# A graph-attention kernel: three more columns of rows moved off GpSimd's indirect DMAs, to SyncE and ScalarE

## The edit

ScalarE fetches source columns 187 and 188 row by row (256 DMAs), 12 ahead of each group of edges and 3 behind each ReLU of a node unit. Column 9 is stored row by row, 40 rows by SyncE and 88 by ScalarE. The indices of the single rows are loaded from DRAM as a flat list by six DMAs and multiplied by the row's bytes there. ScalarE's stores are spread in smaller portions (12, 19, 2 and 5 in each group of the last part). In the loop of edge groups the last part's exponential stands ahead of the edges' square root.

```diff
+    FETCHED = 2
+    FETCHED0 = SINGLE0 - FETCHED
+    SHARED_COL = STORED + ASTORED
+    SHARED = 40
+    POOL0 = SHARED_COL + 1
...
+        def load_single(engine, src_of, dst_of, done):
+            def part(at, of, p0, p1, n, e, step):
+                engine.dma_start(single_idx[0:1, at:at + (p1 - p0) * n].rearrange("a (p c) -> a p c", c=n),
+                                 bass.AP(tensor=of.tensor, offset=of.offset + e, ap=[[0, 1], [step, p1 - p0], [1, n]]),
+                                 allow_slow_non_contiguous=True).then_inc(done, 16)
...
 SyncE:
-            sp.wait_ge(s_single_idx, 48)
+            sp.wait_ge(s_far, 2)
...
-            sp.wait_ge(s_row, 1)
+            sp.wait_ge(s_row, FIRST3[1 + (POOL0 - 1) // N3[0]])
...
+            for e0 in range(AT_SHARED, AT_SHARED + SHARED, STORED_AT_ONCE):
+                e1 = min(e0 + STORED_AT_ONCE, AT_SHARED + SHARED)
+                _, nodes = nc.values_load_multi_w_load_instructions(...)
+                for p, v in enumerate(nodes, e0 - AT_SHARED):
+                    sp.dma_start(out_bytes[ds(v, ROW_BYTES)], base[p:p + 1, SHARED_COL, :].bitcast(u8), bounds_check="skip_entire_dma"
+                                 ).then_inc(s_single_scat, 16)
 GpSimd:
-                    if j == SHORT_COL or side == 0 and j >= SINGLE0:
+                    if j == SHORT_COL or side == 0 and j >= FETCHED0:
                         continue
 ScalarE:
+            load_single(act, src, dst, s_single_idx)
...
-            act.wait_ge(s_far, 4)
-            act.dma_start(src_single[...], src_far[...]).then_inc(s_single_idx, 16)      # two of these
-            act.wait_ge(s_single_idx, 32)
-            act.dma_start(single_idx[:], src_single.rearrange("(a p) w -> a (p w)", a=1)).then_inc(s_single_idx, 16)
...
+            def rows_fetched():
+                act.wait_ge(s_far, 2)
+                for e0 in range(0, EP * FETCHED, AT_ONCE):
+                    e1 = min(e0 + AT_ONCE, EP * FETCHED)
+                    _, nodes = nc.values_load_multi_w_load_instructions(...)
+                    for e, v in enumerate(nodes, e0):
+                        p, j = e // FETCHED, FETCHED0 + e % FETCHED
+                        act.dma_start(ends[p:p + 1, 0, j, :].bitcast(u8), x_bytes[ds(v, ROW_BYTES)]).then_inc(s_fetched, 16)
+                        yield
...
+                fetch_some(12 if g < NG - 3 else EP * FETCHED)
+                if t is not None:
+                    third_exp(t)
                 act.wait_ge(s_evar, g + 1)
                 nc.scalar.activation(stde[:, 0:2 * n], vare[:, 0:2 * n], ACT.Sqrt, ...).then_inc(s_estd, 1)
...
-                if t is not None:
-                    third_exp(t)
                 edge_relu(g, 0)
...
-                    node_relu(m)
+                    node_relu(m, 3)
...
+            store_some(32)
...
-                third_exp(t, stored)
-                next(stored, None)
-                third_rows(t)
+                third_exp(t, 12)
+                store_some(19)
+                third_rows(t, (2, 5))
 VectorE:
-            dve.wait_ge(s_src[1], 16 * IDX_DMAS[1])
+            dve.wait_ge(s_single_idx, 16 * SINGLE_DMAS)
             V.memset(ends[:, :, SHORT_COL, :], 0.0).then_inc(s_far, 1)
-            V.tensor_scalar(src_far[...], ...).then_inc(s_far, 1)                        # three of these
+            V.tensor_scalar(single_idx[:], single_idx[:], float(ROW_BYTES), None, ALU.mult).then_inc(s_far, 1)
...
+                if c0 + n > FETCHED0:
+                    dve.wait_ge(s_fetched, 16 * EP * FETCHED)
```

More of the change, by code:

```diff
@@ L23, in gnn_kernel @@
     EP = 128
+    EA = 112
     C = -(-E // EP)
@@ L27, in gnn_kernel @@
     COL0 = (0, CA)
+    SHORT = E - EP * (C - 1)
+    SHORT_COL = CA
     EDGE0 = (0, EP * CA)
@@ L30, in gnn_kernel @@
     CB = COLS[1]
-    SHORT = E - EP * (C - 1)
-    SHORT_COL = CA
-    EA = 112
     EARLY = 4
@@ L37, in gnn_kernel @@
     SINGLE0 = C - SINGLE
+    FETCHED = 2
+    FETCHED0 = SINGLE0 - FETCHED
     AT_ONCE = 32
+    AT_FETCHED = 2 * SHORT + EP * SINGLE
     STORED = 6
@@ L45, in gnn_kernel @@
     ASTORED_AT_ONCE = 32
-    POOL0 = STORED + ASTORED
+    SHARED_COL = STORED + ASTORED
+    SHARED = 40
+    POOL0 = SHARED_COL + 1
+    AT_SHORT = EP * STORED
+    AT_SHARED = AT_SHORT + SHORT
+    AT_ACT = AT_SHARED + EP
+    STORE_ROWS = AT_ACT + EP * ASTORED
     assert C % G == 0 and CA % G == 0 and 0 < SHORT < EP and EARLY <= G
@@ L181, in gnn_kernel @@
         scat_idx = sb("scat_idx", [EP, C], i32)
-        single_idx = sb("single_idx", [1, 2 * SHORT + EP * SINGLE], i32)
-        src_far = sb("src_far", [EP, 2 + SINGLE], i32)
+        single_idx = sb("single_idx", [1, AT_FETCHED + EP * FETCHED], i32)
         scat_far = sb("scat_far", [EP, POOL0 + 1], i32)
@@ L220, in gnn_kernel @@
         sqm = sb("sqm", [PN, MN, F])
-        store_idx = sqm[0:1].rearrange("p n f -> p (n f)")[:, 0:EP * POOL0 + SHORT].bitcast(i32)
+        store_idx = sqm[0:1].rearrange("p n f -> p (n f)")[:, 0:STORE_ROWS].bitcast(i32)
         varm = sb("varm", [PN, MN])
@@ L329, in gnn_kernel @@
         dst_sorted = nc.dram_tensor("dst_sorted", [EP * C, 1], i32, kind="Internal").ap()
-        src_single = nc.dram_tensor("src_single", [2 * SHORT + EP * SINGLE, 1], i32, kind="Internal").ap()
-        scat_rows = nc.dram_tensor("scat_rows", [EP * POOL0 + SHORT, 1], i32, kind="Internal").ap()
+        scat_rows = nc.dram_tensor("scat_rows", [STORE_ROWS, 1], i32, kind="Internal").ap()
         attr_sorted = nc.dram_tensor("attr_sorted", [EP * C, HF], fp32, kind="Internal").ap()
@@ L462, in gnn_kernel @@
         s_fixs = sem("s_fixs")
-        s_fixed = sem("s_fixed")
+        s_fetched = sem("s_fetched")
         def biased(which):
@@ L472, in gathered @@
             early = EARLY if g == 0 else 0
-            single = SINGLE if g == NG - 1 else 0
+            single = max(0, c0 + n - max(c0, FETCHED0))
             short = 2 if g == GA else 0
@@ L489, in load_attr @@
                                          ap=[[step * HF, p1 - p0], [1, COLS[k] * HF]])).then_inc(done, 16)
+        SINGLE_DMAS = 6
+        def load_single(engine, src_of, dst_of, done):
[3 more added lines that the diff above has]
+                                 allow_slow_non_contiguous=True).then_inc(done, 16)
+            part(0, src_of, 0, SHORT, 1, EDGE0[1], CB)
+            part(SHORT, dst_of, 0, SHORT, 1, EDGE0[1], CB)
+            last = EDGE0[1] + CB - SINGLE
+            part(2 * SHORT, src_of, 0, SHORT, SINGLE, last, CB)
+            part(2 * SHORT + SHORT * SINGLE, src_of, SHORT, EP, SINGLE, last + SHORT * CB - 1, CB - 1)
+            last -= FETCHED
+            part(AT_FETCHED, src_of, 0, SHORT, FETCHED, last, CB)
+            part(AT_FETCHED + SHORT * FETCHED, src_of, SHORT, EP, FETCHED, last + SHORT * CB - 1, CB - 1)
         EXT_DMAS = 8
@@ L557, in _ @@
                 for e, v in enumerate(nodes, e0):
-                    p, side = e // 2, e % 2
+                    p, side = e % SHORT, e // SHORT
                     sp.dma_start(ends[p:p + 1, side, SHORT_COL, :].bitcast(u8), x_bytes[ds(v, ROW_BYTES)]).then_inc(s_short, 16)
@@ L582, in _ @@
                                  ).then_inc(s_single_scat, 16)
+            for e0 in range(AT_SHARED, AT_SHARED + SHARED, STORED_AT_ONCE):
+                e1 = min(e0 + STORED_AT_ONCE, AT_SHARED + SHARED)
+                _, nodes = nc.values_load_multi_w_load_instructions(
+                    store_idx[:, e0:e1], engines=[mybir.EngineType.SP], min_val=0,
+                    max_val=(N - 1) * ROW_BYTES, skip_runtime_bounds_check_because="a DMA to NOWHERE is skipped")
+                for p, v in enumerate(nodes, e0 - AT_SHARED):
+                    sp.dma_start(out_bytes[ds(v, ROW_BYTES)], base[p:p + 1, SHARED_COL, :].bitcast(u8), bounds_check="skip_entire_dma"
+                                 ).then_inc(s_single_scat, 16)
             sp.wait_ge(s_row, FIRST3[T0[1]] + 1)
@@ L586, in _ @@
                 _, nodes = nc.values_load_multi_w_load_instructions(
-                    store_idx[:, EP * POOL0 + e0:EP * POOL0 + e1], engines=[mybir.EngineType.SP], min_val=0,
+                    store_idx[:, AT_SHORT + e0:AT_SHORT + e1], engines=[mybir.EngineType.SP], min_val=0,
                     max_val=(N - 1) * ROW_BYTES, skip_runtime_bounds_check_because="a DMA to NOWHERE is skipped")
@@ L591, in _ @@
                                  ).then_inc(s_single_scat, 16)
-            sp.wait_ge(s_single_scat, 16 * (EP * STORED + SHORT))
+            sp.wait_ge(s_single_scat, 16 * (EP * STORED + SHARED + SHORT))
         @block.gpsimd
@@ L641, in _ @@
                     load_attr(nc.gpsimd, k, attr_sorted, s_reload)
+                pool.wait_ge(s_single_idx, 16 * SINGLE_DMAS)
+                load_single(nc.gpsimd, src_sorted, dst_sorted, s_reload)
                 load_ext(nc.gpsimd, dst_sorted, s_reload)
@@ L705, in _ @@
```

(78 more changed lines are left out.)

## The program it belongs to

```python
h = relu(layernorm(x))                       # 100000 x 32
en = (h @ W2s + b2s).reshape(n, 2, 32)[src]  # one source row for each edge
ev = (h @ W2d + b2d).reshape(n, 2, 32)[dst]  # one target row for each edge
e = sum(leaky_relu(en + ev, 0.2) * attn, -1, keepdims=True)
alpha = softmax of e over the edges with the same dst
msg = softmax(en * edge_attr * alpha, -1)
g_sum = segment_sum(msg, dst).sum(heads)
out = x + (h + g_sum) @ W1 + b1
```

## Baseline

| | |
|---|---|
| time, median of 3 (range) | 727.58 us (727.12 to 727.62) |
| profiled execution: time, span | 727.16 us, 725.5 us |
| GpSimd (POOL) busy | 547.1 us, 75% |
| VectorE (DVE) busy | 494.6 us, 68% |
| TensorE (PE) busy | 306.9 us, 42% |
| ScalarE (ACT) busy | 182.8 us, 25% |
| single-row DMAs issued by SyncE | 976 gathers, 808 stores |
| single-row DMAs issued by ScalarE | 384 stores |
| granted TensorE clock, mean | 0.695 |

### Profiler output for the unedited kernel

One profiled execution on the slowest core, in us unless ns is written; L12 is line 12 of the kernel. 1 busy time (PEld: TensorE's weight loads), 2 busy tenths in 40 slices (PEclk: granted clock), 3 DMA queues, 4 the chain that ended last, 5 costly groups with the idle time before them and its releaser, 6 DMA issues.

```text
span 725.5 us, 10314 instructions
## 1 busy us (share of the span) xinstructions
PE 306.9 (42%) x1873; PEld 248.8 (34%) x1873; DVE 494.6 (68%) x798; ACT 182.8 (25%) x278; POOL 547.1 (75%) x577
## 2 busy tenths in 40 slices
PE   0055258649543738383837271545112111113720
PEld 0055247448433636363626251433011111112610
DVE  6844588898968787878787574474875666766540
ACT  1212132232315242424242322132112121131110
POOL 6777777777777777777777777777777777777776
PEclk9986569789766978687969695767555555555555
DMA  5996552342314141414131211100000000000000
GB/s 81 280 185 106 129 131 67 76 126 45 97 14 126 16 126 15 127 15 126 16 98 15 70 18 38 15 13 8 9 9 10 14 14 12 13 13 13 14 13 11
DMA packets 28259, 42.17 MB, mean 58 GB/s; under 512 B 15419, under 2 KB 24686, under 8 KB 24938
## 3 DMA queue, kind: packets, MB, share of 16 engines
q10 hardware_dynamic: 5465, 22.80, 10.6%
q0 software_dynamic: 18272, 8.83, 8.6%
q1 hardware_dynamic: 4457, 9.88, 6.6%
HBM read 26.06 MB, written 16.04 MB: 58 GB/s over the span
## 4 chain that ended last, share of the span: by engine, by line
POOL 75%; issue 24%; DMA 0%; POOLq 0%
POOL ends L605 50%; POOL out_dram L664 25%; DMA src_idx<-in_src_dram 0%; POOLq L688 0%; POOLq L617 0%; POOLq L618 0%; POOLq L659 0%; POOLq L661 0%; POOLq L679 0%; POOLq L653 0%
## 5 line engine op out<-in xcount | busy, mean ns | idle before, releaser
L605 POOL DMA_INDIRECT ends<-in_x_dram,dst_idx x195 | 185.0, 949 | 59.4 <-issue 59.4
L664 POOL DMA_INDIRECT out_dram<-ends,scat_idx x186 | 181.4, 975 | 56.7 <-issue 56.7
L605 POOL DMA_INDIRECT ends<-in_x_dram,src_idx x188 | 178.0, 947 | 59.2 <-issue 57.0
L932 PE MATMUL ps_te<-ident,xce 128*128 128x128 f32 x98 | 27.5, 435 | 146.7 <-DVE xce L1258 131.2
L911 PE MATMUL ps_om<-w_blocks,htm 128*125 128x128 f32 x400 | 75.7, 316 | 0.0
L957 PE MATMUL ps_te<-ident,ends 128*128 128x128 f32 x49 | 15.7, 394 | 131.9 <-ACT ends L796 126.9
L1221 DVE TENSOR_TENSOR xm<-ps_om,xm 125x512 f32<-125x512 f32 x50 | 33.5, 687 | 54.6 <-PE ps_om L911 54.5
L932 PEld LDWEIGHTS ps_te<-ident,xce 128*128 128x128 f32 x98 | 17.5, 217 | 153.9 <-DVE xce L1258 133.6
L911 PEld LDWEIGHTS ps_om<-w_blocks,htm 128*125 128x125 f32 x400 | 64.6, 204 | 0.0
L898 PE MATMUL ps_tm<-ident,xcm 125*128 125x125 f32 x200 | 36.1, 310 | 60.2 <-DVE xcm L1213 49.2
L957 PEld LDWEIGHTS ps_te<-ident,ends 128*128 128x128 f32 x49 | 7.3, 189 | 136.0 <-ACT ends L796 129.4
(11 more groups left out here) (215 smaller groups left out, 825.2 us busy)
## 6 DMA issues: line engine op xcount, KB each, us to landing
ends<-in_x_dram SPq DMA_DIRECT2D x976, 0.1 KB
out_dram<-ends SPq DMA_DIRECT2D x808, 0.1 KB
out_dram<-xm ACTq DMA_DIRECT2D x12, 896.0 KB
xm<-in_x_dram ACTq DMA_DIRECT2D x9, 896.0 KB
out_dram<-ends ACTq DMA_DIRECT2D x384, 0.1 KB
ends<-in_x_dram,dst_idx POOLq DMA_INDIRECT x195, 2.4
ends<-in_x_dram,src_idx POOLq DMA_INDIRECT x188, 2.4
out_dram<-ends,scat_idx POOLq DMA_INDIRECT x186, 2.1
```

Of the source, the lines that this page charges most:

```text
L605: nc.gpsimd.indirect_dma_start(ends[:, side, j, :], None, x, bass.IndirectOffsetOnAxis(ap=idx[:, j:j + 1], axis=0)).then_inc(done, 16)
L664: nc.gpsimd.indirect_dma_start(out, bass.IndirectOffsetOnAxis(ap=idx, axis=0), of, None, bounds_check=largest, oob_is_err=False).then_inc( ...
L932: t = nc.tensor.transpose(ps_te[:, o * EP:(o + 1) * EP], flat(xce[:, side, c + a * G:c + (a + 1) * G, :]), ident[0:EP, 0:EP])
```

## Timing with the edit

New time over old: 1.015, so slower.

The changed kernel takes 738.42 us (median of 4, 737.46 to 738.73) against 727.6 us: ratio 1.015, 95% interval 1.0137 to 1.0163. It is slower by 1.5%.

A forecast was written before the change was run, and what follows sets the result against it. GpSimd bounds the kernel before, SyncE's queue after: last issue 713.9 + 22 (own stores 12, ScalarE's stores 10) = 736, plus 3.5 for landing and offset = 739.5, plus 12 for slower gathers = 751 us; range 733 to 776.

The forecast's parts named there:

- GpSimd bounds the kernel, and three indirect DMAs less are 3.8 us: GpSimd's indirect DMAs and issue gaps fill the chain before; three fewer at 1.27 us end GpSimd 3.8 us earlier, near 723.8.
- DVE's rows are 16 us ahead of GpSimd's use of them, which covers ScalarE's additional stores: DVE's last row, at 701.5, stands about 16 us ahead of GpSimd's use, covering the additional stores in ScalarE's pauses.
- The moved exponential is hidden: Edge-group loop: moving the exponential shortens only a stretch that GpSimd hides; no time added to the sum.
- SyncE gets 12 us more by its own forty stores: SyncE's queue: forty more stores at 0.30 us each add 12 us.
- ScalarE's stores slow SyncE's by 0.15 us each, 10 us: SyncE's stores: each ScalarE store delays SyncE about 0.15 us; some 70 more before SyncE ends add 10 us.
- The fetches slow SyncE's gathers by 12 us: SyncE's gathers: ScalarE's 256 fetched rows beside them cost 12 us, taken below the 38 us at a store's price.
- SyncE's queue ends last, 751 us: SyncE's last issue at 736, 739.5 us with landing and offset, plus 12 for slower gathers, sets the time at 751 us.
- the two terms of contention (10 and 12 us): SyncE's queue: ScalarE's stores delay SyncE's stores by 10 us, and ScalarE's fetches delay SyncE's gathers by 12 us.

## Afterwards

### Why the prediction was wrong

The main cause: ScalarE's stores of single rows were cut into portions that no longer match the batches in which it reads their indices. A reading of 32 indices takes 2.1 us; before, it always stood where ScalarE waited for DVE, and with 38 stores in a group and 32 in a batch it falls in most groups between the exponential and the copies for which TensorE and DVE wait. The rows came 18.3 us later at column 184, GpSimd had 3.2 us to spare and waited 15.5 us. With the whole change and the readings back ahead of the exponential the kernel took 726.5 us in place of 738.4; with only the old number of stores but the readings behind the exponential, 742.5.

- *GpSimd bounds the kernel, and three indirect DMAs less are 3.8 us.* Right, and GpSimd also sets the end after the change. But while it starves the saving is worth nothing: with the two gathered columns given back to it the time fell by 2.3 us.
- *DVE's rows are 16 us ahead of GpSimd's use of them, which covers ScalarE's additional stores.* This step failed, and the outcome hangs on it. The forecast took the last row, that of the last four columns. GpSimd takes the eight columns before them first, and those were ready at 700.59 and used from 707.63: 7.0 us, of which the shorter work of GpSimd takes 3.8. And it put the delay at nothing: it counted the stores, and left out where ScalarE reads their indices. The last row came 20.0 us later (721.8 in place of 701.8), which the 16 us would not have covered either. That ScalarE's pauses hold the stores themselves was right: with the readings ahead of the exponential, eight stores more in a group, 88 in all, left the time within about 1 us.
- *The moved exponential is hidden.* Wrong. With it put back behind the square root the time was 3.9 us less; two table loads of 1.28 us, in place of one, and the exponential stood ahead of the square root that DVE waits for, in the very groups after which the last part begins.
- *SyncE gets 12 us more by its own forty stores.* Right: its last issue ends at 725.8 in place of 713.9.
- *ScalarE's stores slow SyncE's by 0.15 us each, 10 us.* Wrong. SyncE's 768 stores took between 241.8 and 242.1 us in all ten kernels measured, whether ScalarE had issued 280 stores by their end (with its readings displaced to places 2 modulo 4) or 459 (with its readings ahead of the exponential); 0.15 us for each of these 179 would be 27 us. The forecast put down to ScalarE that SyncE got slower from 480.5 us on, but in that profile ScalarE's first store comes 26 us later:

```profile
506.72 6.51 ACTq L826 DMA_DIRECT2D out_dram<-ends  x32
```

What slows SyncE is the mixture of its own stores. 379 of the 768, the same ones in all ten kernels, are issued in 0.07 to 0.10 us, the others in 0.22 us or more; 94 of the first 96 are short, and 285 of the other 672. From the start of a store to the next it takes 0.17 to 0.18 us after a short one and 0.33 after a long one, ahead of ScalarE's first store as well as behind it. That the short ones are the rows that the bounds check skips, more frequent at the start of the list, is an argument and no finding.

- *The fetches slow SyncE's gathers by 12 us.* Wrong: 896 gathers took 378.8 us with them, 379.7 without. The Trainium skill (Perfetto Trace Analysis, DMA Instruction — HWDGE) describes one descriptor generator, shared by the issuing engines, that an instruction locks for itself; in these two totals no waiting for it shows.
- *SyncE's queue ends last, 751 us.* Wrong: without SyncE's forty stores the time stayed at 737.6. SyncE is the next limit, not this one: where ScalarE's rows came in time (726.0 and 726.5 us) SyncE's last issue ended at 724.6, GpSimd's near 721. So the direction was forecast for the wrong reason. Without the two terms of contention (10 and 12 us) the forecast's own sum would be 729 us; it came within 12.6 us of the measured time only because it held these in place of GpSimd's wait, which it put at nothing.

What is not split exactly: undoing one part at a time gave 12.4 us (ScalarE's stores; its 88 additional ones left out), 3.9 (exponential) and 2.3 (fetches, net); together that is more than the 10.8 us lost, as GpSimd's spare time and SyncE's end cut each of them differently.

### What to carry to other kernels

Slack between a producer and a busy consumer is to be read at each delivery, not at the last one; the tightest decides, here 7.0 us where the last showed 16. Work that is slipped into an engine's pauses has parts of different length (here 0.1 to 0.2 us for a store, 2.1 us for a batch of indices); the long part is best kept at a fixed, harmless place in the period of the loop, so the batches are cut to the period (here 32 and 8 to a group of 40 stores). A queue that slows down has not been shown to be disturbed by another one: look first at when the other begins and at what the queue itself issues, then change one alone.

### What the runs showed of the hardware

ScalarE's reading of 32 indices of 4 bytes from one partition into registers took 2.0 to 2.4 us when it began at a multiple of four in the list, and 7.0 to 7.2 us when it began at a place 2 modulo 4, that is 0.07 against 0.22 us for an index. Most of the short readings began at a multiple of eight; three began 4 places past one (2.0 to 2.2 us). The kernel with ten long readings behind its exponential took 792.4 us, the one with readings at multiples of eight at nearly the same place 742.5 us. Odd places occur in no run, and why the place matters is not shown. The Trainium skill (Runtime: NRT & Kernel Launch, in the note on TENSOR_LOAD) gives about 200 ns per register for loads of registers from HBM; these indices lie in SBUF, where the longer case comes near that figure and the shorter one takes a third of it.

ScalarE's 256 fetched rows beside SyncE's 896 gathers did not make these measurably slower (378.8 us with them, 379.7 without), and SyncE's 768 stores took 241.8 to 242.1 us beside 280 to 459 stores of ScalarE. Single stores are issued in 0.07 to 0.10 us or in 0.22 us and more, and which of the two is a matter of the row and not of the other queue: the same 379 of SyncE's 768 were short in all ten kernels.
